# A decoder in one launch: the second half of the first expert layer computed entry by entry, with entry 0's self-attention projections placed between entry 1's experts

## What was changed

The experts run in 12 units in place of 8: the first four experts over all rows, then the last four over entry 0's rows, then the same four over entry 1's rows. The norm `post2` becomes `post2_0` and `post2_1`. Entry 0's transpose, its latent, key and query products, and its first spread are put between entry 1's last units on TensorE. Entry 1's stand between the row maxima of entry 0. Only 16 rows are ahead of the loop in place of 24, and the loop takes three in its first two steps. The maxima's split goes from VectorE to ScalarE and GpSimd (`minus_max`, `minus_parts`), most gathers from ScalarE and VectorE to GpSimd, the selection for keys from ScalarE to GpSimd; the fills of ones and zeros are cut in two. The blocks of 10 and 14 idle products between experts and rows go, and two idle products stand ahead of every row slot.

```diff
+        SPREADS = [(kind, b, f) for b in range(B)
+                   for kind, f in (("k", 0), ("k", 1), ("q", 0), ("k", 2), ("q", 1), ("k", 3), ("q", 2), ("q", 3))]
...
+        GATHERED = {
+            "act": [("ka", 0, 0), ("ka", 1, 0)],
+            "dve": [("qa", 0, 0), ("qa", 0, 1), ("qa", 1, 0), ("qx", 0, 0), ("qx", 1, 0)],
+            "pool": [("ka", 0, 1), ("ka", 0, 2), ("ka", 0, 3), ("qa", 0, 2), ("qa", 0, 3),
+                     ("ka", 1, 1), ("ka", 1, 2), ("ka", 1, 3), ("qa", 1, 1), ("qa", 1, 2), ("qa", 1, 3),
+                     ("qx", 0, 1), ("qx", 0, 2), ("qx", 0, 3), ("qx", 1, 1), ("qx", 1, 2), ("qx", 1, 3)],
+        }
...
-        AHEAD = {"a": 24, "x": 18}
-        FIRST_BANKS = {"a": (0, 1, 2, 3), "x": (6, 7, 2, 3)}
+        AHEAD = {"a": 16, "x": 18}
+        FIRST_BANKS = {"a": (1, 2), "x": (6, 7, 2, 3)}
...
-                rate = 3 if L == "x" and not ready else 2
+                rate = 3 if not ready and (L == "x" or n < 2) else 2
...
+        UNITS = [(x, None) for x in range(E0 // 2)] + [(x, b) for b in range(B) for x in range(E0 // 2, E0)]
+        NU0, WHOLE = len(UNITS), E0 // 2
...
+        FRONT = ({"xT": pair(4, 0), "cdown": pair(4, 1), "kr": pair(7, 0), "ks": pair(7, 1),
+                  "ku": pair(3, 0), "qr": pair(6, 0), "qs": pair(6, 1), "qu": pair(4, 0)},
+                 {"xT": pair(5, 0), "cdown": pair(5, 1), "kr": pair(0, 0), "ks": pair(0, 1),
...
-            pool.wait_ge(S["dn0_ps"], E0)
-            nc.gpsimd.memset(v1_all, 1.0).then_inc(S["ones"], 1)
-            root("post2")
...
+            root("post2_0")
+            pool.wait_ge(S["dn0_ps"], 2 * WHOLE + 1)
+            nc.gpsimd.memset(v1_of["x"], 1.0).then_inc(S["ones"], 1)
+            pool.wait_ge(S["ones"], 1)
+            for f in (1, 2, 3):
+                gather_four("ka", 0, f)
+            for f in (2, 3):
+                gather_four("qa", 0, f)
+            root("post2_1")
+            pool.wait_ge(S["dn0_ps"], NU0)
+            nc.gpsimd.memset(v1_of["a"], 1.0).then_inc(S["ones"], 1)
+            pool.wait_ge(S["ones"], 2)
+            nc.gpsimd.memset(first_hidden, 0.0).then_inc(S["x_zero0"], 1)
+            pool.wait_ge(S["x_zero0"], 2)
+            for f in (1, 2, 3):
+                gather_four("ka", 1, f)
+            gather_four("qa", 1, 1)
+            minus_parts("a", 0)
+            gather_four("qa", 1, 2)
+            gather_four("qa", 1, 3)
+            pool.wait_ge(norm_out, normed_tiles("post2_1"))
+            minus_parts("a", 1)
+            nc.gpsimd.tensor_tensor(resid[:], x[:], rv4("Wo_b"), ALU.add).then_inc(S["res_ready"], 1)
+            minus_parts("a", 2)
+            minus_parts("a", 3)
...
+            for k in range(NU0 - 2):
+                gelu0(k)
+            front_cols(0)
+            gelu0(NU0 - 2, (0,))
+            front_latent(0)
+            gelu0(NU0 - 2, (1,))
+            gelu0(NU0 - 1)
...
+                gather_four(0)
+                for n in range(6):
+                    spread(n)
...
+                front_cols(1)
+                spread(6)
+                front_latent(1)
+                spread(7)
+                set_table(ACT.Exp)
+                gather_four(1)
+                minus_max("a", 0, dict(first_banks("a"))["max", 0])
+                for n in range(8, 11):
+                    spread(n)
+                minus_max("a", 1, dict(first_banks("a"))["max", 1])
+                for n in range(11, 16):
...
+            rotated(0, "k")
+            added0(2 * WHOLE + 1)
+            rotated(0, "q")
+            gather_four("qa", 0, 0)
+            gather_four("qa", 0, 1)
+            added0(2 * WHOLE + 2)
+            added0(2 * WHOLE + 3)
+            front_norm(1)
...
+                for (kind, i), bank in slots_beside("a", None):
+                    if kind != "row":
+                        continue
+                    row_max("a", i, bank)
+                    if i == 2:
+                        front_scaled(1)
+                    if i == 6:
+                        rotated(1, "k")
+                    if i == 7:
+                        rotated(1, "q")
+                        gather_four("qa", 1, 0)
...
-            idle_work(1, 14)
-            to_cols(0, x, "xT_ps", "post2")
...
+            for k in range(NU0 - 3):
+                up0(k + 1)
+                down0(k)
+            front_cols(0)
+            up0(NU0 - 2, (0,))
+            front_products(0)
+            up0(NU0 - 2, (1,))
+            latent_products(0)
+            down0(NU0 - 3)
+            up0(NU0 - 1)
+            down0(NU0 - 2)
+            pe.wait_ge(ld["sel_s"], 32)
+            spread_a(0)
+            down0(NU0 - 1)
...
-                idle_work(4, 10)
-                for n in spreads_after(-1):
-                    spread(n)
-                    if n == 0:
-                        idle_work(7, 10)
...
+                for n in (1, 2, 3):
+                    spread_a(n)
+                pe.wait_ge(S["dn0_acc"], NU0)
                 for slot, bank in slots_beside("a", None):
-                    if slot == ("row", 2):
-                        pe.wait_ge(S["va_done"], 1)
-                    if slot == ("row", AHEAD["a"] - 2):
-                        pe.wait_ge(S["a_spread"], len(SPREADS))
-                    fill_slot("a", slot, bank)
-                    if slot[0] == "row":
-                        for n in spreads_after(slot[1]):
-                            spread(n)
-                used("a", first_in("a", range(4)))
+                    fill_slot("a", slot, bank, 2)
+                    if slot == ("row", 1):
+                        spread_a(4)
+                        spread_a(5)
+                    if slot == ("row", 3):
+                        front_cols(1)
+                        spread_a(6)
+                    if slot == ("row", 5):
+                        front_products(1)
+                        spread_a(7)
+                    if slot == ("row", 7):
+                        latent_products(1)
+                    if slot == ("max", 0):
+                        spread_a(8)
+                    if slot == ("row", 11):
+                        spread_a(9)
+                    if slot == ("row", 13):
+                        spread_a(10)
+                    if slot == ("max", 1):
+                        values_a()
+                for n in range(11, 16):
+                    spread_a(n)
+                for slot, bank in slots_beside("a", None)[-2:]:
+                    used("a", slot)
+                pe.wait_ge(S["va_done"], 1)
+                pe.wait_ge(S["a_spread"], len(SPREADS))
```

More of the change, by code:

```diff
@@ L384, in placed_slots, with first_banks @@
             first = first_slots(L)
-            banks = [FIRST_BANKS[L][i % 4] for i in range(len(first) - 2)] + [6, 7]
+            cycle = FIRST_BANKS[L]
+            banks = [cycle[i % len(cycle)] for i in range(len(first))]
+            if L == "x":
+                banks[-2:] = [6, 7]
             return ([(None, s, bank) for s, bank in zip(first, banks)]
                     + [(n, s, 6 + i % 2) for i, (n, s) in enumerate(later_slots(L))])
+        def first_banks(L):
+            return [(s, bank) for n, s, bank in placed_slots(L) if n is None]
         def slots_beside(L, n):
@@ L452, in stack_x @@
             heads = slice(HB * half, HB * half + HB)
-            sp.wait_ge(S[f"x_zero{half}"], 1)
+            sp.wait_ge(S[f"x_zero{half}"], 2 - half)
             for c in range(PARTS * PARTS):
@@ L663, in _ @@
[L663 to L674, removed]
+            pool.wait_ge(S["dn0_ps"], WHOLE)
@@ new lines, in _ @@
+            nc.gpsimd.memset(late_hidden, 0.0).then_inc(S["x_zero0"], 1)
+            pool.wait_ge(S["x_zero0"], 1)
+            pool.wait_ge(ld["sel_s"], 32)
+            by_parts = lambda t: t[:, :, 0:STACK].rearrange("p h (a i d) -> p h a i d", a=PARTS, i=PARTS)
+            for i in range(PARTS):
+                nc.gpsimd.tensor_copy(by_parts(sel_k)[:, :, i], by_parts(sel_s)[:, :, :, i]
+                                      ).then_inc(S["sel_k"], 1)
+            pool.wait_ge(S["sel_k"], PARTS)
@@ new lines, in gather_four @@
+            def gather_four(name, b, f):
+                cols = slice(b * T, (b + 1) * T)
+                at = GATHERED["pool"].index((name, b, f))
+                dst = fours_k if name == "ka" else fours
+                pool.wait_ge(S[{"ka": "a_k_parts", "qa": "a_q_parts", "qx": "x_q_parts"}[name]],
+                             PARTS * (b + 1))
+                for i in range(PARTS):
+                    nc.gpsimd.tensor_copy(dst[32 * i:32 * i + 32, f, cols],
+                                          parts1[name][32 * f:32 * f + 32, i, cols]
+                                          ).then_inc(S["fours_pool"], 1)
+                    pool.wait_ge(S["fours_pool"], PARTS * at + i + 1)
@@ L675, in minus_parts @@
+            def minus_parts(L, k):
+                m, done = k % 2, S[f"{L}_nm_done"]
```

(146 more changed lines are left out.)

297 lines of the change are left out of this document (127 added, 170 removed).

## The computation

```python
# first layer, experts: 8 experts, top 2 of them weighted per row, all 8 computed
for e in range(8):
    w_e = sum(where(top_i == e, routing_w, 0))
    h = gelu(xf @ expert_w1[e].T)                 # 128 -> 512
    out = out + h @ expert_w2[e].T * w_e[:, None]  # 512 -> 128
x = layernorm(x + out)
# second layer, self-attention: 16 heads of 8 features, keys and queries through latents
ct_q  = x @ Wd_q_w + Wd_q_b                       # 128 -> 64
query = heads(ct_q @ Wu_q_w + b) + heads(rope(ct_q @ Wq_r_w + b))
ct_kv = x @ Wd_kv_w + Wd_kv_b                     # 128 -> 64
key   = heads(ct_kv @ Wu_k_w + b) + heads(rope(x @ Wk_r_w + b))
value = heads(ct_kv @ Wu_v_w + b)
attn  = softmax(query @ key.T / sqrt(16 + 64 + 64))
x = layernorm(x + (attn @ value) @ Wo_w + Wo_b)
# then cross-attention and a second expert layer
```

## Baseline

| | before |
|---|---|
| measured time, median of 2 | 470.02 us |
| profiled execution | 469.83 us, span 468.0 us |
| TensorE busy (PE) | 423.7 us, 91% of the span, 2886 instructions |
| VectorE busy (DVE) | 295.2 us, 63% |
| ScalarE busy (ACT) | 214.4 us, 46% |
| GpSimd busy (POOL) | 158.7 us, 34% |
| chain that ended last | PE 64%, DVE 17%, ACT 6%, POOL 5%, issue 5% |
| VectorE adds the first expert (L1209) | from 216.7 us |
| products of the identity (L1536, `ps<-ident`) | 240 instructions, 33.7 us busy |

### Profiler output for the unedited kernel

How to read it: one execution, slowest core, us unless ns; L and a number is a source line. 1 busy time by engine, 2 the same in 40 slices (tenths; PEclk the granted TensorE clock), 3 DMA queues, 4 the chain that set the end, 5 groups by cost and what they waited for, 6 DMA issues and landing times.

```text
span 468.0 us, 7623 instructions
## 1 busy us (share of the span) xinstructions
PE 423.7 (91%) x2886; PEld 271.5 (58%) x2886; DVE 295.2 (63%) x691; ACT 214.4 (46%) x294; POOL 158.7 (34%) x180
## 2 busy tenths in 40 slices
PE   5897989999999999789999797879869999999985
PEld 5575635445554557457677754534546555567975
DVE  4789976676677763522510567994688887246744
ACT  1785613333333332133323349757446544566550
POOL 3326647877777774200300400000264323200000
PEclk9999999999999999899999987899998999999999
DMA  8712000000014111340153150000000000001000
GB/s 308 282 39 75 1 0 2 1 1 1 0 34 162 35 42 45 105 174 1 69 69 37 37 73 13 3 4 2 0 2 2 3 2 2 2 2 35 0 1 22
DMA packets 8079, 19.78 MB, mean 42 GB/s; under 512 B 1958, under 2 KB 3974, under 8 KB 7526
## 3 DMA queue, kind: packets, MB, share of 16 engines
q1 hardware_dynamic: 8044, 19.30, 14.4%
HBM read 17.26 MB, written 1.15 MB: 39 GB/s over the span
## 4 chain that ended last, share of the span: by engine, by line
PE 64%; DVE 17%; ACT 6%; POOL 5%; issue 5%; DMA 2%; SPq 1%; DVEq 0%; POOLq 0%; ACTq 0%
PE ps L1536 61%; DVE mx_a L1287 2%; DVE ps L1283 2%; POOL big L629 2%; ACT big L832 1%; DVE big L1096 1%; SPq L491 1%; POOL rstd L566 1%; DVE ps L1091 1%; DMA big<-mid 1%; DVE big L1168 1%; POOL big L636 1%; PE ps L1548 1%; DVE big L1159 1%; PE ps L1920 1%
## 5 line engine op out<-in xcount | busy, mean ns | idle before, releaser
L1536 PE MATMUL ps<-big,late 128*32 128x256 f32 (+4 forms) x800 | 104.5, 382 | 5.4 <-DVE mid L1017 2.2
L842 ACT ACTIVATE big<-ps 128x1024 f32<-128x1024 f32 x48 | 49.1, 1024 | 36.1 <-PE ps L1536 35.7
L1536 PEld LDWEIGHTS ps<-big,late 128*32 128x32 f32 (+3 forms) x800 | 39.1, 116 | 44.9 <-issue 18.4
L1536 PE MATMUL ps<-late,big 128*128 128x128 f32 (+1 forms) x448 | 63.9, 275 | 0.3 <-DVE mx_a L1287 0.3
L796 ACT ACTIVATE big<-ps 128x1024 f32<-128x1024 f32 x32 | 32.8, 1025 | 65.2 <-PE ps L1536 54.7
L1536 PEld LDWEIGHTS ps<-late,big 128*128 128x128 f32 (+1 forms) x448 | 46.3, 152 | 19.5 <-issue 12.8
L564 POOL TENSOR_SCALAR vareps<-meanvar 128x2 f32<-128x2 f32 (+2 forms) x12 | 2.8, 229 | 144.8 <-DVE meanvar L991 141.0
L629 POOL TENSOR_TENSOR big<-big 128x512 f32<-128x512 f32 x32 | 41.0, 1284 | 28.1 <-DVE big L1168 28.1
L1168 DVE TENSOR_SCALAR big<-big 128x1024 f32<-128x1024 f32 x32 | 27.7, 865 | 33.3 <-ACT big L796 33.3
L1283 DVE CUSTOM_DVE_ANT_0 ps<-ps,big 128x512 f32<-128x512 f32 x64 | 42.9, 705 | 8.1 <-PE ps L1536 6.9
L1536 PE MATMUL ps<-ident 128*128 128x128 f32 x240 | 33.7, 289 | 5.8 <-DMA ident<-in_ident 5.8
(11 more groups left out here) (259 smaller groups left out, 708.2 us busy)
## 6 DMA issues: line engine op xcount, KB each, us to landing
attn_w<-in_w_x SPq DMA_DIRECT2D x1, 2560.0 KB, 13.0
big<-parts_kx SPq DMA_DIRECT2D x18, 128.0 KB
late<-in_w_up SPq DMA_DIRECT2D x1, 2048.0 KB, 8.5
late<-in_w_dn SPq DMA_DIRECT2D x4, 512.0 KB, 4.0
attn_w<-in_w_up SPq DMA_DIRECT2D x1, 1024.0 KB, 7.5
attn_w<-in_w_dn SPq DMA_DIRECT2D x1, 1024.0 KB, 9.5
big<-mid SPq DMA_DIRECT2D x24, 32.0 KB, 1.8
parts_kx<-ctx_r SPq DMA_DIRECT2D x1, 768.0 KB, 3.2
```

Of the source, the lines that this page charges most:

```text
L842: nc.scalar.activation(ex1[:, n % 3, :].rearrange("p (r n) -> p r n", r=2), ps[:, 2 * (n % 2):2 * (n % 2) + 2, :], ACT.Exp, scale=scale).t ...
L1536: return nc.tensor.matmul(o, lhsT, rhs, start=start, stop=stop, skip_group_check=shared)
```

## Measured

New time over old: 1.0049, so close to no change.

The changed kernel took 472.66 us (median of 34 runs, 469.50 to 474.44) and the kernel before 470.37 us (33 runs): the ratio is 1.0049, with a 95% interval of 1.0036 to 1.0061, or about 2.3 us slower. 456 us had been forecast.

A forecast was written before the change was run, and what follows sets the result against it. TensorE's experts were taken to bound the kernel until 262.2 us, then a chain of small steps to 311.2 us. Loop 19 us sooner, 5 us given back: 470 - 19 + 5 = 456 us, range 449 to 466 us.

The forecast's parts named there:

- The mechanism: Before the self-attention's loop: half of the front leaves the chain, entry 0's part hidden under entry 1's experts; loop starts 19 us sooner.
- The step that failed: From experts' end near 267 us: ScalarE 21 us, VectorE's maxima and entry 1 work, GpSimd to near 290; loop starts near 292.
- The size before: Kernel before, experts' end to loop start: a chain of small steps from 262.2 to 311.2 us, 49 us, no engine full.
- The experts' stretch: TensorE's experts: entry 0's front products, one spread and a few short waits push their end from 262.2 to about 267 us.
- The loop's cost: Given back: eight more rows inside the loop, about 3 us, and some waits at the 0.50 clock, about 2 us.
- The way to the other side: GpSimd's serial list holds entry 1's norm and every spread, TensorE at half clock: loop starts near 308, runs 5 us longer; 472 us.

## Looking back

### Why the prediction was wrong

**The mechanism was right, and its gain was given away by the order of the instructions.** The prediction said that entry 0's part of the front (projections, rope, split, gathers) would hide under entry 1's experts, and that the loop of the self-attention would start 19 us sooner. It hides. But TensorE executes the rest in one fixed order: entry 1's part of the front, the row slots (products into a bank, whose row maxima VectorE then takes), the turning of these maxima, and the spreads (products that lay the gathered parts over stacked rows). In that order it stood idle for 4.78 us at the turning of the first maxima, because VectorE was doing entry 1's queries between slots 7 and 8, and five of entry 1's spreads stood behind all sixteen maxima. With only that order changed (VectorE's queries two slots later, the spreads ahead of the last maxima, no work added or removed) the kernel was 0.9923 times the kernel before, where the change as made is 1.0049. That is 5.9 us, and a kernel faster than before in place of slower. So the order is the main cause that the change brings no gain, and it is shown. It is not the whole of the miss: the reordered kernel, 466.7 us by its ratio, is still some 11 us above the forecast of 456 us.

In the traces the reordered kernel is 6.5 us shorter from the end of the experts to the first exponent (30.3 us in place of 36.8) and 1.7 us shorter in the loop. The Trainium skill, "PSUM — Partial Sum Buffer", Engine vs sequencer instructions, says that TensorE's products start and complete in program order. The trace agrees: entry 1's first spread had its gathered parts at 287.2 us and ran behind the turning, at 292.7 us.

**The step that failed** is the one that added each engine's work from 267 us on and took the longest list for the time: ScalarE's 21 us, VectorE's 19 us, GpSimd to near 290 us, so that the loop starts at 292 us. The lists do not run side by side. A slot passes from TensorE to VectorE and back through a bank, a spread from TensorE to ScalarE and back, and both sit in TensorE's one queue. 25 us was forecast from the end of the experts to the first exponent, 36.8 us was measured. The order accounts for 6.5 of the 11.8 us. The cause of the other 5.3 us stays open. A part of it that the traces show is the rhythm of the slots: 0.86 us each where they follow one another over two banks, and the prediction counted 0.64 us of VectorE's maximum for each. What of that is the number of banks was not tested by itself.

**The size before was misread.** The prediction took 49 us, from 262.2 to 311.2 us, for the same stretch of the kernel before. The row of the chain at 311.25 us is not the start of the loop: the first exponent starts at 308.96 us and the last expert's sum ends at 263.35 us, so the stretch was 45.6 us. That alone is 3.4 us of gain that was never there.

**The experts' stretch was sized nearly right.** 5 us more was forecast, for entry 0's products and waits, and 6.6 us was measured. Among the waits, which the prediction called short, is one of 1.28 us: TensorE stood behind a bias sum of VectorE, which stood behind a fill of 1.91 us on GpSimd.

**The loop's cost was right, in both its terms.** 3 us was forecast for eight slots moved into it and 2 us for half clock; the loop took 4.5 us more. With the eight slots taken out again, in the reordered kernel, it took 23.9 us in place of 27.2, so they cost 3.3 us there. With TensorE's clock held at 1.00 by idle products and the order of the change, it took 27.2 us in place of 28.9, so half clock cost some 1.7 us. Both are differences of single traces: with only GpSimd's copies doubled, the loop took 27.9 us in place of 28.9 as well. Ahead of the loop the eight slots cost 7.4 us, and that kernel was 1.1% slower than the reordered one: moving them in was not a loss.

**The way to the other side had the right numbers and the wrong reason.** It named 472 us, with the loop starting near 308 us, if GpSimd's serial list held every spread. 472.66 us was measured, and the first exponent starts at 309.0 us in the trace. That is luck: with entry 1's gathers on GpSimd made twice, 7 to 8 us more work, the ratio was 1.0039, no higher than without, so GpSimd has slack. Half clock does appear (0.50 from 292 to 296 and from 308 to 312 us), but it follows from the waits. With the gaps filled by idle products and the clock at 1.00 from 284 to 316 us, 1.4 us came back, within the uncertainty of 0 to 3 us, while the stretch from the experts to the first exponent stayed at 35.9 us.

So the balance is +6.6 us in the experts, -8.8 us up to the loop and +4.5 us in the loop, 2.3 us in all; and the range of 449 to 466 us had left no room for an order that gives back what the overlap wins.

### What to carry to other kernels

When a phase is laid beside another, write down for each in-order queue what stands directly behind each wait, and check what the engine that ends the wait is doing at that moment. The sum of each engine's work is only a lower bound for a stretch in which results pass to and fro through few buffers. Put work whose data are ready ahead of slots that wait for a busy engine: here moving lines without changing any work was worth 1.3%. To read a gain from a trace, mark the same events in both kernels (last sum, first exponent) and not pieces of the chain of waits, since a piece of the chain may begin in the middle of a phase. And hold the stretches against the measured times: in these traces what lies outside the changed stretches varied by up to 4.5 us (349.9 to 354.4 us), more than most of the effects looked for.

### What was not expected of the hardware

Doubling 18 copies on GpSimd, 7 to 8 us in all, did not move the time. Filling gaps of up to 5 us on TensorE with idle products kept the granted clock at 1.00, but the time fell by only 1.4 us, and the intervals allow 0 to 3 us. Taking away the 32 idle products ahead of the slots shortened the stretch up to the loop by 2.3 us, although the clock was granted at 0.57 to 0.59 there in place of 0.73 to 0.93. In this stretch, made of waits between engines, TensorE's clock mattered little.
